# Third norm's table loaded ahead of a copy; one-column products in two pieces

## The edit

In norm 2 (only there) the table load stands before the filler in ScalarE's order, and the copy of the adapter's keys (`k3_put`) moves behind both tanh activations. TensorE's order there is unchanged. In norm 3, TensorE computes four of the eight one-column products, then the late keys, then the other four; they still share one bank. Nothing is added or left out.

```diff
--- before.py
+++ after.py
@@ -203,6 +203,8 @@
             out, scaled = each(("center", n), of=of), scaled or [None] * len(of)
             for s in of:
                 out += [("rstd", s, n)] + [("pick_first",)] * (n == 4 and s == 0) + [scaled[s]] * (scaled[s] is not None)
+            if n == 2:
+                return out + [("table", table)] + list(filler)
             return out + list(filler) + [("table", table)] * bool(table)
         if n == 6:
             i = out.index(filler[0])
@@ -233,7 +235,7 @@
     out += attend(0, between={0: [("q_stack", 0, 1), ("v_put", 0)], 1: [("q_stack", 0, 2)], 3: [("q_stack", 0, 3)]})
     out += norm(1, table=GELU, filler=[("k", 2, 0)]) + [("residual_bias", 1)]
     out += mlp(0)
-    out += norm(2, table=EXP_TANH, filler=[("v", 2), ("k3", 0)]) + each(("shift",)) + [("v_put", 2)] + each(("lora",)) + [("mean_weights",)]
+    out += norm(2, table=EXP_TANH, filler=[("v", 2), ("k3", 0)]) + each(("shift",)) + [("v_put", 2)] + each(("lora",)) + [("k3_put",), ("mean_weights",)]
     decay, values, keys, receptance, gate = range(NMIX)
     out += each(("lowrank", decay)) + [("lowrank", 0, keys)] + each(("mix", decay)) + [("warm", 3), ("mixed", 0, decay), ("lowrank", 1, keys), ("mixed", 1, decay)]
     out += each(("mix", values), ("mix", keys), ("mixed", values)) + [("decay",)] + each(("mix", receptance), ("lowrank", gate), ("mixed", keys), ("mix", gate))
@@ -244,7 +246,7 @@
         out += [("spread", m)] * (m < STEPS) + [("scan", m)] + [("gather", m - SCAN_LAG - 1)] * (m > SCAN_LAG) + during.get(m, [])
     out += [("gather", STEPS - 1)]
     out += [("bonus",)] + each(("wkv",)) + each(("hcenter",)) + [("warm", 2)] + each(("hrstd",)) + [("fold_k3",)] + each(("rwkv_out",))
-    out += norm(3, table=SIGMOID, filler=[("fold_bias", 4), ("k", 2, 1)]) + each(("shift2",), ("ffn",)) + [("bias_put", 4), ("late_keys",)] + [("table", LOG_EXP)] + each(("ffn_out",))
+    out += norm(3, table=SIGMOID, filler=[("fold_bias", 4, 0), ("k", 2, 1), ("fold_bias", 4, 1)]) + each(("shift2",), ("ffn",)) + [("bias_put", 4), ("late_keys",)] + [("table", LOG_EXP)] + each(("ffn_out",))
     out += norm(4, filler=[("fold_row",), ("k_half", 0)]) + [("pick", 0), ("k_half", 1), ("q", 1, 0), ("row_put",), ("burst", 1, 0, 4)]
     out += attend(1, own, {0: [("k", 1, 1), ("q", 1, 1), ("v", 1)], 2: [("fold_bias", 5), ("v_put", 1)], 3: [("burst", 1, 4, 4), ("bias_put", 5)], 9: [("pick", 1)]})
     out += [("residual_bias", 2)] + norm(5, own) + [("q", 2, 0), ("burst", 2, 0, 4)]
@@ -265,7 +267,7 @@
         k, u, count = a
         return [("scores", k, u + g) for g in range(count)]
     if kind == "fold_bias":
-        return [("bias", a[0])]
+        return [("bias", a[0])] * (a[1:] != [1])
     if kind == "v3":
         return [("v3",)] * (a[0] == 0)
     if kind == "k_half":
@@ -825,15 +827,20 @@
                 pe.wait_ge(norm_squared[s], n + 1)
                 average(("var", s, n), *(Y[:, t, s, :] for t in range(DT)))
 
-            def fold_bias(n):
+            def fold_bias(n, piece=None):
+
                 name, mts = FOLDED[n]
-                weights_there(name)
-                pe.wait_ge(vectors_loaded, 16)
-                ps = open_bank(("bias", n))
-                for mt in range(mts):
+                first, end = (0, mts) if piece is None else (piece * mts // 2, (piece + 1) * mts // 2)
+                if first == 0:
+                    weights_there(name)
+                    pe.wait_ge(vectors_loaded, 16)
+                    open_bank(("bias", n))
+                ps = bank(("bias", n))
+                for mt in range(first, end):
                     for kt in range(DT):
                         last = pe.matmul(ps[:, mt:mt + 1], wt(name, kt, mt * P, (mt + 1) * P), vcol(f"ln{n}_b", kt), start=(kt == 0), stop=(kt == DT - 1))
-                close_bank(("bias", n), last)
+                if end == mts:
+                    close_bank(("bias", n), last)
 
             def fold_row():
                 ps = open_bank(("bias_row",))
@@ -1315,7 +1322,12 @@
             def copied(name, out, scale=1.0):
                 act.activation(out[:, :, :], two(take((name,))), ACT.Copy, scale=scale).then_inc(drain_sem((name,)), 1)
 
-            def adapter_keys(mt):
+            def first_adapter_keys():
+                adapter_keys(0, late=True)
+
+            def adapter_keys(mt, late=False):
+                if mt == 0 and not late:
+                    return
                 key = ("k3", mt)
                 act.activation(K3[:, mt, :], take(key)[:, 0:S], ACT.Copy).then_inc(drain_sem(key), 1)
 
@@ -1338,7 +1350,7 @@
                 key = ("probsT3",)
                 act.activation(PT3, rows_of(take(key)), ACT.Copy).then_inc(drain_sem(key), 1)
 
-            stages = dict(table=table, k_half=keys_half, late_keys=late_keys, mean_weights=mean_weights, k=keys, center=center, rstd=rstd, normed=normed, q=queries, k_stack=stack_keys, q_stack=stack_queries, gate=gate, att=att, inverse_turn=inverse, fc=fc, lora=lora, mixed=mixed,
+            stages = dict(table=table, k3_put=first_adapter_keys, k_half=keys_half, late_keys=late_keys, mean_weights=mean_weights, k=keys, center=center, rstd=rstd, normed=normed, q=queries, k_stack=stack_keys, q_stack=stack_queries, gate=gate, att=att, inverse_turn=inverse, fc=fc, lora=lora, mixed=mixed,
                           decay=decay, hcenter=hcenter, hrstd=hrstd, ffn=ffn, k3=adapter_keys, v3=adapter_values, fold_k3=fold_keys,
                           fold_v3=fold_values, adapt_scores=adapt_scores, adapt_turn=adapt_turn)
```

## The computation

```
# block 1, time mixing (its first norm is the kernel's norm 2)
xa  = _ln(x, ln1_w, ln1_b)
sx  = concatenate([state[:, 1:2] - xa[:, :1], xa[:, :-1] - xa[:, 1:]], axis=1)
xxx = tanh((xa + sx * maa_x) @ maa_w1).reshape(b, l, 5, DM)   # "lora"
xxx = einsum('blfd,fde->blfe', xxx, maa_w2)                   # "lowrank"
...
# block 1, channel mixing (its second norm is the kernel's norm 3)
xc = _ln(x1, ln2_w, ln2_b)
xk2, xr2 = xc + sx2 * ffn_maa_k, xc + sx2 * ffn_maa_r
rr = sigmoid(xr2 @ Wfr.T)
kk = square(relu(xk2 @ Wfk.T))
x1 = x1 + rr * (kk @ Wfv.T)
...
# block 2: ln(x, ln1_s, ln1_b) @ w_qkv; the part that ln1_b adds to q and k does not depend on x
# block 2's second attention: k = encoder_states @ w_kv (its second half: the "late keys")
# block 3: k = einsum('bsh,oh->bso', h_lojban, w_k)             # the adapter's keys, "k3"
```

## Where the time went without the edit

| | |
|---|---|
| time, median of 3 runs | 189.34 us (188.71 to 191.01) |
| profiled execution | 189.08 us, span of its slowest core (core 7) 187.3 us |
| spans of cores 0 to 7 | 185.6, 186.4, 186.1, 184.9, 186.0, 186.7, 187.0, 187.3 us |
| mean granted clock, cores 0 to 7 | 1.000, 0.991, 1.000, 1.000, 1.000, 0.991, 0.991, 0.991 |
| busy on core 7 | PE 169.6 us (91%), DVE 114.0 (61%), ACT 101.3 (54%), POOL 37.9 (20%) |
| PEclk, slices 0 to 39 of core 7 | 9 (90% or more) in all but slice 23, counted from 0, which is 6 |

### One profiled run, no edit

How to read it: one execution, slowest core, us unless ns; L and a number is a source line. 1 busy time by engine, 2 the same in 40 slices (tenths; PEclk the granted TensorE clock), 3 DMA queues, 4 the chain that set the end, 5 groups by cost and what they waited for, 6 DMA issues and landing times. The chain is left out here.

```text
span 187.3 us, 3575 instructions; the slowest of 8 cores (184.9 to 187.3 us)
## 1 busy us (share of the span) xinstructions
PE 169.6 (91%) x1256; PEld 136.2 (73%) x1256; DVE 114.0 (61%) x295; ACT 101.3 (54%) x291; POOL 37.9 (20%) x50
## 2 busy tenths in 40 slices
PE   7978799989999999999999999889969789699993
PEld 2857556667899787999977899658558535487952
DVE  4363989744501379779985493659995189932023
ACT  2353898934771474721365465638961459706710
POOL 8933006108000002618940000000000200002000
PEclk9999999999999999999999969999999999999999
DMA  6625579999993490000000000000000000000000
GB/s 167 167 61 134 127 172 259 297 327 352 323 344 158 143 301 7 3 0 2 0 2 3 2 0 0 0 3 0 0 3 0 0 2 5 0 3 0 0 0 28
DMA packets 5283, 15.89 MB, mean 85 GB/s; under 512 B 866, under 2 KB 3058, under 8 KB 4498
## 3 DMA queue, kind: packets, MB, share of 16 engines
q1 hardware_dynamic: 4832, 15.28, 26.9%
q10 hardware_dynamic: 434, 0.40, 0.7%
HBM read 14.94 MB, written 0.72 MB: 84 GB/s over the span
## 5 line engine op out<-in xcount | busy, mean ns | idle before, releaser
L747 PE MATMUL bank<-AREA,W 128*128 128x128 f32 x280 | 35.5, 283 | 0.6 <-DVE AREA L1556 0.6
L747 PEld LDWEIGHTS bank<-AREA,W 128*128 128x128 f32 x280 | 33.6, 196 | 2.6 <-DVE AREA L1556 1.1
L904 PE MATMUL bank<-CON,AREA 128*128 128x128 f32 x128 | 19.6, 278 | 4.1 <-ACT AREA L1243 4.0
L904 PEld LDWEIGHTS bank<-CON,AREA 128*128 128x128 f32 x128 | 14.0, 140 | 9.7 <-issue 9.3
L1243 ACT ACTIVATE AREA<-AREA,NM 128x256 f32<-128x256 f32 x32 | 15.9, 501 | 6.4 <-DVE NM L1532 6.3
L747 PEld LDWEIGHTS bank<-Y,W 128*128 128x128 f32 x124 | 15.1, 191 | 5.4 <-DVE Y L1480 2.2
L1200 ACT ACTIVATE Y<-AREA 128x256 f32<-128x256 f32 x12 | 5.0, 416 | 25.9 <-DVE AREA L1473 25.9
L747 PE MATMUL bank<-Y,W 128*128 128x128 f32 (+1 forms) x124 | 17.1, 291 | 1.8 <-DVE Y L1480 0.7
L1243 ACT ACTIVATE AREA<-bank,NM 128x256 f32<-128x256 f32 x32 | 14.8, 477 | 4.0 <-DVE NM L1520 4.0
L924 PE MATMUL bank<-AREA,VP 128*32 128x128 f32 (+1 forms) x192 | 14.8, 312 | 0.0
L715 PE MATMUL bank<-IDLE 128*128 128x512 bf16 x42 | 13.0, 445 | 1.0 <-DVE IDLE L1354 1.0
(11 more groups left out here) (199 smaller groups left out, 316.6 us busy)
## 6 DMA issues: line engine op xcount, KB each, us to landing
W<-wts SPq DMA_DIRECT2D x2, 2048.0 KB, 12.2
W<-wts SPq DMA_DIRECT2D x2, 768.0 KB, 15.2
W<-wts SPq DMA_DIRECT2D x1, 1536.0 KB, 28.3
W<-wts SPq DMA_DIRECT2D x1, 1280.0 KB, 20.7
W<-wts SPq DMA_DIRECT2D x1, 1152.0 KB, 17.6
W<-wts SPq DMA_DIRECT2D x1, 1024.0 KB, 24.5
W<-wts SPq DMA_DIRECT2D x2, 256.0 KB, 5.9
SP<-con SPq DMA_DIRECT2D x1, 512.0 KB, 15.6
```

What stands on the lines that cost most here:

```text
L747: last = pe.matmul(ps[:, mt * n:(mt + 1) * n], wt(name, kt, m0 + mt * P, m0 + (mt + 1) * P), rhs(kt), start=(kt == 0), stop=(kt == kts - 1))
L904: last = pe.transpose(ps[:, kt * S + i * R:kt * S + (i + 1) * R], PR[:, (BEFORE[k] + v) % HEADS, i, kt * P:(kt + 1) * P], ident)
```

## Measured

Faster: a run takes 0.57% less time than it did.

| | before | after |
|---|---|---|
| time, median of 20 runs | 190.01 us (188.51 to 209.51) | 188.75 us (188.06 to 190.42) |
| ratio | | 0.9943, 95% interval 0.9921 to 0.9965 |
| profiled execution | 189.08 us | 188.81 us |
| its spans, cores 0 to 7 | 185.6 186.4 186.1 184.9 186.0 186.7 187.0 187.3 | 184.3 185.8 185.0 187.0 184.4 186.3 184.9 185.5 |
| its mean granted clocks | 1.000 0.991 1.000 1.000 1.000 0.991 0.991 0.991 | 1.000 1.000 1.000 0.998 1.000 0.999 1.000 1.000 |

The kernel became 0.57% faster, about 1.1 us. The interval runs from 0.7 to 1.5 us. The medians lie 1.26 us apart, but two slow runs of the kernel before, of 203.80 and 209.51 us, are left out of the ratio.

A forecast was written before the change was run, and what follows sets the result against it. TensorE, busy for 91% of the span, was taken to set the pace at both places. The sum was 189.34 - 1.2 (clock) - 0.1 (table load) = 188.0 us; the stated prediction was 188.1 us, range 187.3 to 189.3.

The forecast's parts named there:

- this part: Norm 3's one-column products, split around the late keys: TensorE's clock stays up on most cores, a gain of 1.2 us.
- The table's move: Norm 2, ScalarE: first tanh starts about 0.7 us sooner, but only some 0.1 us of this reaches TensorE.
- The step that fell short: Norm 3: two pieces of eight records leave the clock alone on most cores, as two half-length blocks show no dip.
- the ground it was counted from: Whole kernel before the change: 189.34 us, from which the gains of 1.2 and 0.1 us were subtracted.
- The forecast gain of 1.2 to 1.3 us: Whole kernel: 1.2 us from the clock in norm 3, and 0.1 us from the table load in norm 2.
- The new slowest core: Whole span: core 7 would end at 185.7 us, leaving core 2, which has no dip, slowest at 186.1 us.

## Looking back

### Why the prediction was nearly right

**The main cause.** The change gains by keeping TensorE's clock up. In the kernel before, sixteen records of one-column products follow directly on a norm's sums, and the late keys, dense products of 256 columns, on them. In the profiled execution the granted clock fell from 2.4 to 1.2 GHz, for about 3.4 us, behind or within these records on four of eight cores, which makes the stretch up to the next norm's first sum 9.98 us long in place of 8.38. A core in one execution is called a core run here. On a second chip, 93 of 224 core runs (42%) of the kernel before had such a dip by their mean clock. With only the products split around the late keys it was 10 of 88 (11%) and the time 0.9947 of the kernel before. With only the table load moved it stayed at 28 of 64 (44%), and the time at 0.9992. With the table load moved and the products left unbroken in their old place, but given 128 equal columns in place of one, 6 of 64 core runs (9%) had dips, against 22 of 56 of the kernel before beside it on a third chip, and the time was 0.9923. The order, the number of records and the length of the undisturbed stretch (8.37 us) were those of the kernel before. So most of the dips come from the single columns, and not from the place or the number of the records alone.

The Trainium skill says, in "TensorE: Matmul & The Clock Gate", section "What's actually happening", that the gate follows how busy the engine has been recently, and tells of two levels. The levels agree with this trace: the granted clock was 1.00 and 0.50. "Busy" has to be read with care, for the profile shows TensorE 100% busy in the one-column stretch and in the dip alike.

**From rates to the time.** All eight cores count, as the time is that of the slowest. On the second chip at least one core dipped in 27 of 28 runs of the kernel before, and in 24 of them the slowest core was one of those; with the split alone it was 6 and 3 of 11. The slowest core's span fell by 1.18 us on average (188.99 to 187.81). Some 0.3 us of this are due to fewer dips in the first MLP in those runs, which the split doesn't touch: among runs with equally many of these it fell by 0.8 to 0.9 us. That is still more than the 0.31 x 1.6 = 0.5 us that one core saves on average by the rates. The prediction gave this part 1.2 us: the slowest core, 187.3 us, loses its dip, and a core without one, 186.1 us, becomes the slowest. The size was near, and partly by luck, for it rests on one execution and takes no dips to be left.

**The table's move: right in kind, mis-sized.** The table load for the tanh was moved ahead of a copy. The prediction gave this 0.1 us, the gap between the second stream's product end (69.63 us) and the low-rank products' start (69.76 us). It measured 0.2 us on every core of the first chip: these start 2.12 to 2.13 us after the first product in place of 2.33 to 2.34. The ends of matmul records are modelled. With the first tanh done early, the low-rank records start 0.07 us before the product's modelled end. No later stage gave it back: the time from there to the scan is 9.85 us in both, so the copy behind the tanhs held nothing up that counts. In the time of the whole kernel these 0.2 us don't show by themselves: with the table's move alone the interval of the ratio is 0.995 to 1.0034. The load itself took 1.28 us, just as the Trainium skill's "ScalarE activation tables: per-element evaluation and per-set limits", section "What a function is on this engine", has it (1283 ns).

**The step that fell short.** The prediction expected the clock to stay up on most cores because each piece would be half as long, as two other blocks of eight records show no dip. It did stay up on most, but the length of the unbroken run isn't the whole cause. With the table load moved and all sixteen records in one run, but behind the late keys and not behind the norm's sums, only 4 of 80 core runs dipped. And with each piece computed twice, so that sixteen records stand on either side of the late keys, 20 of 24 dipped, the slowest cores lost up to 5.1 us, and the time was 1.0301 of the kernel before. So where the one-column work stands counts, and how much of it there is in the neighbourhood, and not one run's length alone.

**The predicted time.** 188.1 us was forecast and 188.75 measured, inside the range of 187.3 to 189.3 (the sum in the prediction itself comes to 188.0). Most of the difference lies in the ground it was counted from: three runs gave 189.34 us for the kernel before, twenty gave 190.01. The forecast gain of 1.2 to 1.3 us stands against 1.1 us measured. The new slowest core was forecast at 186.1 us. Over the 20 runs after, the slowest core's span is 187.0 us on average. In the profiled one it is a core that has no dip and only starts the values' product late (66.56 us, where the latest before was 65.40). In 12 of the 20 runs some core still has a dip (15 of 160 core runs), and in 4 of them it is the slowest.

**What stays open.** Where the remaining 9% of dips lie isn't known: none of the three profiled runs with eight records in a piece (the split alone, and the changed kernel on two chips) has one in channel mixing. How the sums ahead of the products and the products together bring the dip about was not taken apart further, nor whether the dense products behind them matter.

### What to carry to other kernels

Products with a single column keep TensorE busy in the profile but can cost it its clock, and the dense work behind them pays. Put dense products between them (dips on 11% of core runs in place of 42%), put them behind dense products and not behind a norm's sums (5%), or give them more columns (9%; with 128 the stretch took as long as with one here). Compare the same stretch core by core: one core with the loss and one without price it (1.6 us), and where the slowest of eight cores counts, its rate weighs more than its average. A stage that is moved also moves the PSUM banks behind it, which cost 0.83 us when the late keys stood ahead of the one-column products and took their bank one turn earlier.

### What was not expected of the hardware

- One-column and 128-column fp32 records take nearly the same time at the upper clock: sixteen in 1.84 and 1.95 us, and the stretch with them takes 8.37 to 8.39 us with either.
- All six profiled dips with sixteen one-column records lost 1.7 us of clock (the length of the dip times the share of the clock that was missing); with thirty-two records they lost 1.7, 3.4 or 5.1 us.
- When the dip starts varies over the cores of one execution: by the windows of the kernel before, 1.5 to 2.5 us after the first one-column record. The other four of the eight cores had none, with the same instructions.
